# Neighbourhood layer: values taken out of PSUM by VectorE with their bias in the same addition

**Trace summary.** The page is one execution under the profiler, slowest core; times in us unless marked ns, Lnnn a source line. Parts: engine busy times, 40 slices in busy tenths (PEclk is TensorE's granted clock), DMA queues, the critical chain, the costliest instruction groups (busy, mean ns, idle before and its releaser), DMA issues. The chain is left out here.

```text
span 2529.0 us, 73252 instructions
## 1 busy us (share of the span) xinstructions
PE 2241.8 (89%) x31853; PEld 1319.3 (52%) x31853; DVE 1651.3 (65%) x2452; ACT 1217.2 (48%) x2218; POOL 1031.9 (41%) x628
## 2 busy tenths in 40 slices
PE   4998968999899982999896999899976599999999
PEld 2555644555555562555653555555555255555554
DVE  4765767997799343667576898689624755555554
ACT  1120125777678820121113777677842455555554
POOL 1854003777477852459001677567764000000000
PEclk9999988999999985999898999999986799999999
DMA  4001264210100045000226310010033432232230
GB/s 121 2 1 52 66 186 114 53 47 14 29 21 15 8 118 161 6 1 14 104 76 177 84 48 23 23 27 17 11 76 117 141 103 81 74 103 81 73 96 15
DMA packets 169024, 163.01 MB, mean 64 GB/s; under 512 B 47508, under 2 KB 166194, under 8 KB 167442
## 3 DMA queue, kind: packets, MB, share of 16 engines
q1 hardware_dynamic: 160364, 153.94, 20.9%
q10 hardware_dynamic: 8330, 4.30, 0.8%
HBM read 112.35 MB, written 45.65 MB: 62 GB/s over the span
## 5 line engine op out<-in xcount | busy, mean ns | idle before, releaser
L1210 ACT ACTIVATE probs<-banks 128x512 f32<-128x512 f32 (+1 forms) x1300 | 708.0, 580 | 203.1 <-PE banks L1297 137.1
L1164 POOL TENSOR_TENSOR pairs<-probs 128x1024 f32<-128x1024 f32 (+1 forms) x288 | 655.2, 2282 | 297.7 <-ACT probs L1210 218.6
L1222 DVE TENSOR_REDUCE top<-banks 128x3 f32<-128x1536 f32 (+5 forms) x364 | 576.5, 1584 | 160.3 <-PE banks L1276 88.3
L1297 PE MATMUL banks<-q_terms,k_terms 97*32 97x256 f16 (+2 forms) x11552 | 480.3, 262 | 21.4 <-issue 12.9
L1316 PE MATMUL banks<-probs,values 128*32 128x256 f32 (+2 forms) x5792 | 403.4, 356 | 16.6 <-issue 13.6
L1297 PEld LDWEIGHTS banks<-q_terms,k_terms 97*32 97x32 f16 x11552 | 241.6, 96 | 227.2 <-ACT probs L1210 111.2
L398 POOL TENSOR_TENSOR scores<-biased,nmask 112x1008 f32<-112x1008 f32 x112 | 235.4, 2108 | 179.3 <-DVE biased L498 123.8
L1825 PE MATMUL banks<-xs,w_sb 128*128 128x448 f16 x1344 | 275.1, 355 | 8.0 <-DVE xs L1753 5.3
L1847 PE MATMUL banks<-hid,w_sb 128*128 128x448 f16 x1344 | 272.4, 353 | 0.0
L1223 DVE TENSOR_REDUCE top<-banks 128x1 f32<-128x512 f32 (+5 forms) x364 | 226.5, 622 | 0.0
L1765 DVE SCALAR_TENSOR_TENSOR weighed<-gel,up_h,comb_b 128x896 f32<-128x896 f32 x112 | 129.0, 1152 | 144.5 <-ACT gel L1660 144.2
(11 more groups left out here) (191 smaller groups left out, 2550.1 us busy)
## 6 DMA issues: line engine op xcount, KB each, us to landing
comb_b<-comb_rows SPq DMA_DIRECT2D x14, 1792.0 KB
parts<-split SPq DMA_DIRECT2D x56, 224.0 KB, 3.1
q_terms<-parts SPq DMA_DIRECT2D x144, 64.0 KB
wide<-in_x SPq DMA_DIRECT2D x4, 1568.0 KB, 8.6
keys<-in_x SPq DMA_DIRECT2D x4, 1568.0 KB, 8.6
stream_rows<-tiles SPq DMA_DIRECT2D x2, 3136.0 KB, 13.9
v_rows<-v_tile SPq DMA_DIRECT2D x56, 112.0 KB, 3.0
tiles_again<-stream_rows SPq DMA_DIRECT2D x14, 448.0 KB, 10.1
```

The costliest lines, as they stand in the source:

```text
L1164: pool.tensor_tensor(pairs[:, n % PAIRS, :, 0:w], probs[:, step % STEPS, :, 0:w], probs[:, (step + 1) % STEPS, :, 0:w], ALU.add).then_inc( ...
L1210: act.activation(probs[0:keys, step % STEPS, h:h + heads, at:w], scores_at(ps[ST[slot[u] % len(ST)]], s, j, heads), ACT.Exp, scale=rate).t ...
L1222: dve.tensor_reduce(top[0:rows, r % 2, 0:HC - 1, kb], banks[0:rows, TRIO:TRIO + HC - 1, 0:w], AX.X, ALU.max).then_inc(max_done, 1)
L1297: mm = pe.matmul(bank[lane:lane + 32, col + at:col + w], k_terms[c][:, h + k, 128 * tile + lane:128 * tile + lane + 32], q_terms[:, b, h + ...
```

**Timings so far.**

| what | number |
|---|---|
| time, median of three | 2531.3 us |
| profiled execution's own time | 2530.78 us |
| its span | 2529.0 us |
| busy: TensorE, VectorE, ScalarE, GpSimd | 2241.8, 1651.3, 1217.2, 1031.9 us |
| granted TensorE clock, mean | 0.945 of full speed |
| granted clock, 60 to 131 us (first pass) | 1.00 |
| L437, ScalarE copies the values, x112 | 266 ns each |
| L598, the bias product, x112 | 221 ns each |
| L495 and L498, VectorE adds 784 and 224 columns of position bias | 975 and 381 ns each |
| L529, VectorE gathers 252 columns | 411 ns each |
| DMA of an image's half (`wide`), 1568 KB, issue to landing | 8.6 us |
| second image: issue of `wide` | 982.36 us |
| second image: splitting of the bias, statistics | from 995.53, from 997.33 us |

**Computes.**

```python
qkv = jnp.einsum('oc,bchw->bohw', qkv_w, x) + qkv_b[None, :, None, None]
q, k, v = (qkv[:, :C], qkv[:, C:2 * C], qkv[:, 2 * C:])
...
attn = jnp.einsum('bnld,bnldk->bnlk', qh, k_g)
attn = attn + bias[None]
out = jnp.einsum('bnlk,bnlkd->bnld', attn, v_g)
```

**Change tried.** The value bias is loaded as one row broadcast to 112 partitions instead of three single rows, and it is no longer split into bfloat16 parts. TensorE's third product of a tile's values falls away, and so do ScalarE's copy and the two clears of GpSimd for it. VectorE takes the values out of PSUM and adds the bias in the same instruction, as the first thing of each step. The number of value buffers (six) and all the other waits are as they were.

```diff
-            sp.wait_ge(rows_clear, 1)
             row = qkv0_b[2 * CH:3 * CH].rearrange("(a c) -> a c", a=1)
-            for k in range(3):
-                sp.dma_start(vb[32 * k:32 * k + 1, :], row).then_inc(vb_in, 16)
+            sp.dma_start(vb[0:PT, :], row.broadcast_to([PT, CH])).then_inc(vb_in, 16)
...
-            pool.memset(vb[:], 0.0).then_inc(rows_clear, 1)
...
-            pool.memset(vb_ones[:], 1.0).then_inc(rows_clear, 1)
...
-                for i in range(NT):
-                    n = c * NT + i
-                    act.wait_ge(v_ready, n + 1)
-                    if n >= NV:
-                        act.wait_ge(o_ready, n - NV + 1)
-                    act.copy(v_tile[0:PT, n % NV, :], ps[V_BANK[n % 2]][0:PT, 0:128]).then_inc(v_evac, 1)
...
-            dve.wait_ge(vb_in, 48)
-            dve.tensor_copy(vb_parts[0:VW, :], vb[0:VW, :]).then_inc(vb_done, 1)
-            dve.wait_ge(vb_done, 1)
-            dve.tensor_tensor(vb_rest[0:VW, :], vb[0:VW, :], vb_parts[0:VW, :], ALU.subtract).then_inc(vb_done, 1)
-            dve.wait_ge(vb_done, 2)
-            dve.tensor_copy(vb_mid[0:VW, :], vb_rest[0:VW, :]).then_inc(vb_done, 1)
-            dve.wait_ge(vb_done, 3)
-            dve.tensor_copy(vb_parts[32:64, :], vb_mid[32:64, :]).then_inc(vb_done, 1)
-            dve.tensor_tensor(vb_parts[64:VW, :], vb_rest[64:VW, :], vb_mid[64:VW, :], ALU.subtract).then_inc(vb_done, 1)
...
+            def take_values(n):
+                c = n // NT
+                dve.wait_ge(v_ready, n + 1)
+                if n == 0:
+                    dve.wait_ge(vb_in, 16)
+                if n >= NV:
+                    dve.wait_ge(o_ready, n - NV + 1)
+                dve.tensor_tensor(v_tile[0:PT, n % NV, :], ps[V_BANK[n % 2]][0:PT, 0:128], vb[0:PT, c * 128:(c + 1) * 128],
+                                  ALU.add).then_inc(v_evac, 1)
...
                 for i in range(NT):
+                    take_values(c * NT + i)
                     add_bias(c * NT + i)
...
-                    pe.wait_ge(vb_done, 5)
-                    pe.wait_ge(rows_clear, 2)
                 for k in range(CC):
-                    pe.matmul(bank[0:PT, 0:128], xn[:, k, i * PT:(i + 1) * PT],
-                              wqkv[:, k, 2 * CH + c * 128:2 * CH + (c + 1) * 128], start=(k == 0), stop=False)
-                mm = pe.matmul(bank[0:PT, 0:128], vb_ones[0:VW, :], vb_parts[0:VW, c * 128:(c + 1) * 128], start=False, stop=True)
+                    mm = pe.matmul(bank[0:PT, 0:128], xn[:, k, i * PT:(i + 1) * PT],
+                                   wqkv[:, k, 2 * CH + c * 128:2 * CH + (c + 1) * 128], start=(k == 0), stop=(k == CC - 1))
```

More of the change, by code:

```diff
@@ L256, in neighbourhood_layer @@
     V_BANK = (4, 7)
-    VW = 2 * 32 + 1
     with ExitStack() as mem:
@@ L276, in neighbourhood_layer @@
         vb = sb("vb", [128, CH])
[L277 to L280, removed]
         pb_row = sb("pb_row", [128, CH])
@@ L307, in neighbourhood_layer @@
         w_in, tab_in, vb_in, border_in = sem("w_in"), sem("tab_in"), sem("vb_in"), sem("border_in")
-        rows_clear, pick_set, tables_clear, q_clear = sem("rows_clear"), sem("pick_set"), sem("tables_clear"), sem("q_clear")
-        summed_clear, vb_done, kbias_done, corner_in_done = sem("summed_clear"), sem("vb_done"), sem("kbias_done"), sem("corner_in_done")
+        pick_set, tables_clear, q_clear = sem("pick_set"), sem("tables_clear"), sem("q_clear")
+        summed_clear, kbias_done, corner_in_done = sem("summed_clear"), sem("kbias_done"), sem("corner_in_done")
         raw_done, chan_done, gm_ready, gm_copied = sem("raw_done"), sem("chan_done"), sem("gm_ready"), sem("gm_copied")
```

**After the run.** The kernel needs nearly the same time, 0.48% less.

| | before | changed |
|---|---|---|
| median of 18 runs | 2532.73 us | 2520.55 us |
| lowest, highest | 2521.62, 2544.28 us | 2515.10, 2527.89 us |
| ratio, 95% interval | | 0.9952 (0.9938 to 0.9965) |
| profiled execution's span | 2529.0 us | 2513.4 us |

The interval is 8.9 to 15.7 us of gain, with 12.2 us (0.48%) in its middle; 21 us were forecast (2510 us), in a range of 2500 to 2521 us. Of the 15.6 us between the two spans, 5.2 us lie between the end of the first image's second pass and the start of the second image (225.03 to 982.36 us before, 223.51 to 975.65 us after), most of which is code that the change does not touch.

The account below looks back on a forecast made before the run. The prediction took TensorE to set the pace of the 112 tile steps and late bias rows to delay the second image's start. From 2531.3 us it subtracted 16 and 5 us, giving 2510.3 us, range 2500 to 2521 us.

Parts of the forecast that it names:

- TensorE sets the pace of a step: In the neighbourhood layer's 112 tile steps, TensorE's products follow without a gap for 2.36 us; VectorE idles 0.75 us.
- Taking the bias product away saves the 0.15 us from its start to that of the scores, 16 us in all: In the 112 tile steps, each falls from 2.36 to about 2.21 us; 16 of 16.8 us are counted.
- VectorE's addition fits into its idle time: In each tile step, VectorE's added 128-column addition takes less than 0.38 us and fits into 0.75 or 0.60 us idle.
- GpSimd stays under the step: In each tile step, GpSimd's mask product needs 2.11 us, below the shortened step of about 2.21 us.
- The second image starts 5 us sooner: At the second image's start, statistics no longer wait for bias rows: 5 to 6 us sooner, 5 us counted.
- Nothing is gained in the first image: At the first image's start, the square root at 28.93 us waits behind ScalarE's table transfers, not VectorE: no gain.
- The time ends slower through VectorE, 2545 us: In the tile steps, VectorE's addition delays GpSimd's masks, adding 13 us, about 2545 us; slower by over 0.3% given 0.05.

**Why the prediction had the direction right and the size too high.**

The main cause of the measured 12.2 us is twofold, and both parts were measured by themselves. With the bias split moved behind the statistics and nothing else changed, the kernel took 2524.62 us against 2533.48 us (ratio 0.9963, 0.9945 to 0.9981). With the steps changed and the start left as it was, it took 2524.91 us (ratio 0.9970, 0.9957 to 0.9983). The two gains by themselves, 9.4 us (4.8 to 13.9) and 7.6 us (4.3 to 10.9), add up to more than the 12.2 us, but their intervals allow for it. In the traces of the kernel before and the changed one, the second image's first query product came 30.91 - 24.08 = 6.83 us sooner behind the issue of the image, as VectorE no longer waits for the bias rows ahead of the statistics, and the shorter steps took 6.2 us off the four passes (279.54 to 273.35 us). Taken back were 35.47 - 34.54 = 0.93 us at the start of the first image and 2.3 us between the first query product and the first value product of the four passes (25.73, 23.62, 26.17 and 23.62 us before, 26.18, 25.31, 25.33 and 24.66 us after), which is mostly the granted clock told of below. The sum is 9.8 us, inside the interval of 8.9 to 15.7 us.

The measured 2520.55 us lies 0.45 us inside the stated range of 2500 to 2521 us. That it does is in part luck: the gain of the steps was set more than twice too high, and the start of the second image, which gave 6.83 us where 5 us were counted, made up for a small part of it.

- "TensorE sets the pace of a step": right. It had no gap within a step before or after, and with ScalarE taking the values out again (and their bias left out), so that VectorE was relieved of them, a step stayed at 2.30 us and the kernel at 2520.52 us.
- "Taking the bias product away saves the 0.15 us from its start to that of the scores, 16 us in all": **this is the step that failed.** It was mis-sized: a step went from 2.36 us to 2.30 us, 0.06 us, and the first pass's 28 steps from 69.49 us to 67.72 us, so the steps gave 6.2 us and not 16. The distance from a product to the next belongs to the pair, not to the product. A value pass (each float32 product is two passes) starts 0.11 us behind another value pass; the first score product, which uses 64 rows of the array where the values use 128, starts 0.20 us behind the last value pass, and did so 0.15 us behind the shorter bias product. The 0.09 us on top of the 0.11 us are paid once at the change of shape, whoever stands last, so the removal brought 0.11 + 0.15 - 0.20 us. It is shown, each by one trace: with the score products over 128 rows the distance fell to 0.11 us and their weights were loaded ahead; with TensorE's semaphore wait moved away from between the two it stayed at 0.20 us.
- The Trainium skill, "TensorEngine Tiling (Array Packing)", Key Properties, says: "Mode switching requires drain: Changing tiling mode (not just tile) drains the TensorE". These traces agree: the switch from 128 to 64 rows costs 0.09 us ahead of the first 64-row product, which is the part that the forecast missed, and 0.10 us more until the next ones (0.33 us where it is 0.23 us without a switch), which the kernel before paid as well.
- "VectorE's addition fits into its idle time": right. It took 0.28 us, and the wait for the scores went from 0.75 us to 0.51 us.
- "GpSimd stays under the step": right, its mask product took 2.11 us and the step 2.30 us.
- "The second image starts 5 us sooner": right in kind, and a little small. VectorE had waited 12.58 us for three bias rows that stood behind the weights in the queue, while the statistics can begin on the first half of the image, 6.93 us after the issue, and not only after 8.6 us. The late landing of the projection weights, which the 5 us allowed for, did hold TensorE: its first product came 1.28 us after the statistics instead of 0.15 us, about 1.1 us lost.
- "Nothing is gained in the first image": right that the square root waits for ScalarE's queue of table transfers, but the early broadcast load made that queue slower: the issue of 18 transfers took 14.8 to 15.7 us in four kernels with that load and 13.90 us in the four without it early. Moved late, the first query product came at 34.50 us again.
- "The time ends slower through VectorE, 2545 us": no run showed it.

What stays open is a part of the granted clock. In the query and key products at the start of each image's second pass, TensorE took 21.31 to 21.32 us in all four such stretches of the kernels with the bias product, and 22.35 to 23.01 us in ten of the twelve stretches of the six kernels without it (21.31 us in the other two). The windows of the changed kernel at the end of the first pass (TensorE alone: start and end, length, busy time; granted clock):

```profile
124.00:127.00 3.00, 2.21 (x33) 1.00 0.00 0
127.00:130.00 3.00, 1.87 (x25) 0.90 0.00 0
130.00:133.00 3.00, 3.00 (x5) 0.53 0.00 0
133.00:136.00 3.00, 3.00 (x9) 1.00 0.00 0
```

and of the kernel before:

```profile
124.00:127.00 3.00, 2.60 (x38) 1.00 0.00 0
127.00:130.00 3.00, 1.48 (x25) 1.00 0.00 0
130.00:133.00 3.00, 3.00 (x9) 1.00 0.02 5
```

TensorE was busy for only 1.87 of the three microseconds as the pass ran out, and then was granted 0.53 of its speed, about 1.2 instead of 2.4 GHz, for some 3 us. Such a fall cost 22.35 - 21.31 = 1.0 us to 23.01 - 21.31 = 1.7 us. But the kernel before was busy for as long over these six microseconds (2.60 + 1.48 us, against 2.21 + 1.87 us) and kept its clock there, and had a fall of its own at 154 us. Whether the shorter steps bring these falls about, or only shift them, no run here tells; no experiment on it was made.

**What to carry to other kernels.**

To price the removal of a product from TensorE's stream, take the distance of the pair that will then be neighbours, from rows where such a pair already stands, not the distance from the product to the one behind it; where the neighbours use different rows of the array, the change of shape is paid anyway. A hint stood in the timeline before: the bias product, a single bfloat16 pass, held TensorE for 0.15 us ahead of the 64-row scores, while a float32 pass of as many columns held it for 0.11 us ahead of another 128-row product. Look for an engine that waits for a small, late transfer ahead of work that doesn't need it: here moving one wait was worth as much as a change in all 112 steps. A load made wider by a broadcast can slow the issue of others (0.93 us on the first image here), so look whether it can stand later in the queue.

**What was not expected of the hardware.**

- The first weights of a 64-row product behind a 128-row product were not loaded ahead: load and product started together, 0.20 us behind the last pass. With 128 rows the load ran 0.11 us ahead, and the distance was 0.11 us. The 64-row weights behind other 64-row products were loaded ahead.
- One broadcast load to 112 partitions in place of three single rows stretched the issue of 18 small transfers on another engine's queue from 13.90 us to between 14.84 and 15.72 us.
